# Cross-attention with a feed-forward layer: Q, K, V and O pieces on four column tiles, and one value step of three moved ahead of a score visit

## The diff under test

Q, K, V and O pieces that lie between score visits are issued as four matmuls on column tiles of 32, in place of one matmul of 128 columns. The Q and K pieces inside the feed-forward stretch of the loop's iterations keep the full array. Value step 9 now stands right behind the first transposes of x, and value step 25 right behind the first V piece for the next batch, ahead of a score visit, where all three of a group stood behind it. The same is done with steps 7 (first iteration) and 12, 17 and 28 (last iteration), where no dense piece stands between the scores.

```diff
+            def strips(n):
+                return [slice(k * (P // n), (k + 1) * (P // n)) for k in range(n)]
+
-            def project_q(t, to):
+            def project_q(t, to, n=1):
                 for c in range(CT):
-                    last = nc.tensor.matmul(to, wq[:, c, t * P:(t + 1) * P], xnT[:, c, :],
-                                            start=(c == 0), stop=(c == CT - 1))
+                    for k in strips(n):
+                        last = nc.tensor.matmul(to[k, :], wq[:, c, t * P:(t + 1) * P][:, k], xnT[:, c, :],
+                                                start=(c == 0), stop=(c == CT - 1))
...
             def project_v(i, to):
                 for kk, kc in enumerate(V_PIECES[i]):
                     for c in range(CT):
-                        last = nc.tensor.matmul(to[:, kk * D:(kk + 1) * D], ctx_s[:, c, kc * P:(kc + 1) * P],
-                                                wv[:, c, :], start=(c == 0), stop=(c == CT - 1))
+                        for k in strips(4):
+                            last = nc.tensor.matmul(to[k, kk * D:(kk + 1) * D], ctx_s[:, c, kc * P:(kc + 1) * P][:, k],
+                                                    wv[:, c, :], start=(c == 0), stop=(c == CT - 1))
...
             def project_o(a, c, to):
                 for m in range(2):
-                    last = nc.tensor.matmul(to[:, m * D:(m + 1) * D],
-                                            attnT[:, c, (2 * a + m) * P:(2 * a + m + 1) * P], wo[:, c, :],
-                                            start=(c == 0 and m == 0), stop=(c == CT - 1 and m == 1),
-                                            skip_group_check=True)
+                    tokens = attnT[:, c, (2 * a + m) * P:(2 * a + m + 1) * P]
+                    for k in strips(4):
+                        last = nc.tensor.matmul(to[k, m * D:(m + 1) * D], tokens[:, k], wo[:, c, :],
+                                                start=(c == 0 and m == 0), stop=(c == CT - 1 and m == 1),
+                                                skip_group_check=True)
...
                         project_o(0, c, bank[1])
+                else:
+                    values(n, 7)
                 for e in range(19, 22):
                     scores(n, e)
-                values(n, 7)
                 if not first:
+                    values(n, 7)
                     pe.wait_ge(o_taken, 2 * p + 1)
...
                     transpose_x(0, bank[0])
+                values(n, 9)
                 for e in range(25, 28):
                     scores(n, e)
-                for j in range(9, 12):
+                for j in range(10, 12):
                     values(n, j)
...
                     transpose_x(1, bank[0])
+                else:
+                    values(n, 12)
                 for e in range(30, 32):
                     scores(n, e)
-                for j in range(12, 15):
+                for j in range(13 if last else 12, 15):
                     values(n, j)
...
-                    project_k(0, bank[0])
+                    project_k(0, bank[0], 4)
...
-                if not last:
-                    project_q(0, bank[1])
+                if last:
+                    values(n, 17)
+                else:
+                    project_q(0, bank[1], 4)
                 for e in range(41, 44):
                     scores(n, e)
-                for j in range(17, 20):
+                for j in range(18 if last else 17, 20):
                     values(n, j)
...
-                    project_k(3, bank[1])
+                    project_k(3, bank[1], 4)
...
                     project_v(0, bank[0])
+                values(n, 25)
                 for e in range(57, 60):
                     scores(n, e)
-                for j in range(25, 28):
+                for j in range(26, 28):
                     values(n, j)
...
                     project_v(1, bank[0])
+                else:
+                    values(n, 28)
                 for e in range(62, 64):
                     scores(n, e)
-                for j in range(28, 31):
+                for j in range(29 if last else 28, 31):
                     values(n, j)
```

More of the change, by code:

```diff
@@ L295, in transpose_x, with project_k @@
                 last.then_inc(tx_ready, 1)
-            def project_q(t, to):
+            def strips(n):
+                return [slice(k * (P // n), (k + 1) * (P // n)) for k in range(n)]
+            def project_q(t, to, n=1):
                 for c in range(CT):
-                    last = nc.tensor.matmul(to, wq[:, c, t * P:(t + 1) * P], xnT[:, c, :],
-                                            start=(c == 0), stop=(c == CT - 1))
+                    for k in strips(n):
+                        last = nc.tensor.matmul(to[k, :], wq[:, c, t * P:(t + 1) * P][:, k], xnT[:, c, :],
+                                                start=(c == 0), stop=(c == CT - 1))
                 last.then_inc(q_ready, 1)
-            def project_k(i, to):
+            def project_k(i, to, n=1):
                 half, t = divmod(i, CT)
                 for c in range(CT):
-                    last = nc.tensor.matmul(to, wk[:, c, t * P:(t + 1) * P], ctx_s[:, c, half * S:(half + 1) * S],
-                                            start=(c == 0), stop=(c == CT - 1))
+                    for k in strips(n):
+                        last = nc.tensor.matmul(to[k, :], wk[:, c, t * P:(t + 1) * P][:, k],
+                                                ctx_s[:, c, half * S:(half + 1) * S],
+                                                start=(c == 0), stop=(c == CT - 1))
                 last.then_inc(k_ready, 1)
@@ L493, in iteration @@
                     pe.wait_ge(q_lo, 2 * n + 3)
-                    project_q(1, bank[1])
+                    project_q(1, bank[1], 4)
                     scores(n, 44)
@@ L497, in iteration @@
                     pe.wait_ge(q_lo, 2 * n + 4)
-                    project_k(1, bank[1])
+                    project_k(1, bank[1], 4)
                 elif last:
@@ L541, in iteration @@
                     pe.wait_ge(k_lo, 4 * n + 6)
-                    project_k(2, bank[1])
+                    project_k(2, bank[1], 4)
                 for e in range(48, 51):
```

## The program it belongs to

```python
x = x + xattn(layernorm(x), ctx, mask)
x = x + ffn(layernorm(x))

# xattn, with q, k, v split in 16 heads
q, k, v = h @ Wq.T + bq, ctx @ Wk.T + bk, ctx @ Wv.T + bv
attn = softmax(einsum('bhnd,bhtd->bhnt', q, k) / 4 + mask)
out = einsum('bhnt,bhtd->bhnd', attn, v) @ Wo.T + bo

# ffn, with binarised weights alpha * sign(w)
h = gelu(einsum('bsd,hd->bsh', x, bw1) + b1, approximate=False)
out = einsum('bsh,dh->bsd', h, bw2) + b2
```

## Baseline

| what | value |
| --- | --- |
| median of 3 runs | 781.79 us (781.09 to 782.67) |
| profiled execution, its own time | 782.75 us |
| its span in the trace | 781.0 us |
| TensorE matmul (PE) busy | 746.1 us, 96% |
| TensorE weight load (PEld) busy | 378.3 us, 48% |
| ScalarE (ACT) busy | 601.3 us, 77% |
| VectorE (DVE) busy | 465.6 us, 60% |
| granted TensorE clock | 0.99 of full speed |

### Profiler output for the unedited kernel

The page is one execution under the profiler, slowest core; times in us unless marked ns, Lnnn a source line. Parts: engine busy times, 40 slices in busy tenths (PEclk is TensorE's granted clock), DMA queues, the critical chain, the costliest instruction groups (busy, mean ns, idle before and its releaser), DMA issues.

```text
span 781.0 us, 13576 instructions
## 1 busy us (share of the span) xinstructions
PE 746.1 (96%) x4626; PEld 378.3 (48%) x4626; DVE 465.6 (60%) x936; ACT 601.3 (77%) x679; POOL 16.9 (2%) x21
## 2 busy tenths in 40 slices
PE   9899899999999999999999999999999999988895
PEld 6633244364434734347443554437444473433485
DVE  5451376357844587357772677635884468625775
ACT  3389678967888688885888778886788868899763
POOL 0000000000000000000000000000000000000000
PEclk9899999999999999999999999999999999999998
DMA  9993489334891368603894248923587037861001
GB/s 272 172 224 86 86 198 168 90 52 130 169 172 43 54 171 186 154 16 67 182 192 107 38 126 173 152 75 54 141 198 145 0 54 187 179 159 43 1 1 56
DMA packets 42190, 93.15 MB, mean 119 GB/s; under 512 B 10928, under 2 KB 23728, under 8 KB 38832
## 3 DMA queue, kind: packets, MB, share of 16 engines
q1 hardware_dynamic: 42032, 92.52, 53.8%
q10 hardware_dynamic: 128, 0.26, 0.3%
HBM read 38.21 MB, written 4.19 MB: 54 GB/s over the span
## 4 chain that ended last, share of the span: by engine, by line
issue 96%; PE 2%; DVE 1%; POOL 0%; ACT 0%; POOLq 0%; ACTq 0%
PE slot L372 1%; PE bank L383 1%; POOL rstd L281 0%; PE slot L383 0%; DVE ctx_s L898 0%; DVE x_parts L1025 0%; DVE ctx_s L1045 0%; DVE ctx_s L1056 0%; POOLq L283 0%; ACT hf L753 0%; DVE h_parts L1039 0%; ACT h_parts L760 0%; PE bank L328 0%; ACT x_parts L747 0%; POOLq L281 0%
## 5 line engine op out<-in xcount | busy, mean ns | idle before, releaser
L743 ACT ACTIVATE probs<-slot 128x1024 f32<-128x1024 f32 x512 | 488.3, 1027 | 76.7 <-PE slot L348 56.5
L359 PE MATMUL bank<-probs,v_aug 128*32 128x512 f32 x2048 | 241.1, 599 | 1.5 <-DVE k_split L929 1.5
L348 PE MATMUL slot<-q_stack,k_stack 64*128 64x512 f32 x1024 | 191.8, 456 | 20.6 <-ACT probs L743 17.3
L348 PEld LDWEIGHTS slot<-q_stack,k_stack 64*128 64x128 f32 x1024 | 84.1, 186 | 172.0 <-ACT probs L743 128.7
L359 PEld LDWEIGHTS bank<-probs,v_aug 128*32 128x32 f32 x2048 | 56.6, 109 | 125.3 <-issue 99.3
L753 ACT ACTIVATE hf<-slot,b_s,alpha 128x512 f32<-128x512 f32 x64 | 49.1, 777 | 34.7 <-DVE h_parts L1034 28.3
L372 PE MATMUL slot<-x_parts,w_sign 128*128 128x512 f32 x256 | 72.3, 414 | 0.7 <-DVE x_parts L1025 0.7
L313 PE MATMUL bank<-wv,ctx_s 128*128 128x256 f32 x256 | 67.4, 403 | 0.0
L383 PEld LDWEIGHTS slot<-w_sign,h_parts 128*128 128x128 f32 x448 | 58.7, 188 | 5.5 <-DVE h_parts L1034 2.2
L383 PE MATMUL slot<-w_sign,h_parts 128*128 128x256 f32 x448 | 61.3, 284 | 0.0
L306 PE MATMUL bank<-ctx_s,wk 128*128 128x512 f32 x112 | 53.7, 601 | 1.6 <-DVE q_split L922 0.9
(11 more groups left out here) (125 smaller groups left out, 558.3 us busy)
## 6 DMA issues: line engine op xcount, KB each, us to landing
k_stack<-k_split SPq DMA_DIRECT2D x200, 128.0 KB, 4.6
q_stack<-q_split SPq DMA_DIRECT2D x252, 64.0 KB, 2.8
stage<-in_mask SPq DMA_DIRECT2D x16, 512.0 KB, 4.1
xnT<-in_mask SPq DMA_DIRECT2D x16, 512.0 KB, 5.6
ctx_s<-in_ctx_t SPq DMA_DIRECT2D x7, 1024.0 KB, 5.0
k_stack<-k_split SPq DMA_DIRECT2D x112, 64.0 KB, 2.3
xn<-in_x SPq DMA_DIRECT2D x9, 512.0 KB, 3.5
y<-in_x SPq DMA_DIRECT2D x7, 512.0 KB, 4.6
```

Source lines behind the costliest of these rows:

```text
L348: last = nc.tensor.matmul(slot[e % 3][:, a * S:(a + 1) * S], k_stack[ROWS * a:ROWS * (a + 1), p, kc * P:(kc + 1) * P], q_stack[ROWS * a:RO ...
L359: last = nc.tensor.matmul(bank[g % 2][32 * h:32 * h + 32, :], v_aug[:, kc, g % 2, (g // 2) * GH + h, :], probs[:, e % 8, (h % 2) * S:(h % ...
L743: nc.scalar.activation(probs[:, e % 8, :], slot[e % 3][:], ACT.Exp, scale=SCALE).then_inc(exp_done, 1)
```

## A guess before measuring

The prediction took TensorE, busy 96% of the span, to bound the attention part. Tiles 4.9 us, moved steps 9.8 us and first and last iterations 2 us, less 2 us, gave -14.7 us: 767 us, range 759 to 776.

## Measured

Faster: a run takes 2.5% less time than it did.

| | before | after |
| --- | --- | --- |
| median | 782.17 us (781.09 to 782.67, 4 runs) | 762.42 us (761.64 to 763.06, 4 runs) |
| ratio | | 0.975, 95% interval 0.9734 to 0.9765 |
| span of the profiled execution | 781.0 us | 760.6 us |
| PE busy | 746.1 us, 96% | 739.2 us, 97% |
| ACT busy | 601.3 us, 77% | 597.1 us, 79% |

A forecast was written before the change was run, and what follows sets the result against it.

The forecast's parts named there:

- The two loop steps: Value steps moved behind the transposes and the one-block V piece fill TensorE's waits for ScalarE: 9.8 us over seven iterations.
- The tiles: Q, K, V and O pieces between scores, cut in four: 0.07 us saved at each of 70 visits, 4.9 us.
- the first weight load: At the start of each visit between scores: nothing hides it, taken as the source of the 0.07 us saved.
- 2 us off: Deduction from the summed gain for visits where ScalarE then sets the pace: 2 us.
- The first and last iterations: Holes of the same kind there, filled by moved value steps, may bring an estimated 2 us.
- The feared case: 256-column pieces paced by instructions, 0.43 us a pass: 82 us more, about 849 us; slower had chance 0.08.
- the right sign: In a value step, the four loads of a pass end within 0.13 us, said to speak against instruction pacing.

## Afterwards

### Why the prediction was right in direction and 5 us too cautious

**The main cause: a value step fills the wait for ScalarE.** TensorE waited for a free score slot wherever only four transposes, a one-block V piece or nothing lay between two score visits. With the steps moved and every piece on the full array, an inner iteration took 90.60 us instead of 92.27 us; with the tiles alone it took 92.13 us, and with both 90.44 us. The waits booked at the scores fell from 17.3 to 5.2 us. When half of each exponential was left out, so that ScalarE was no longer late, the same moves gained nothing in an inner iteration (88.88 against 88.84 us): they pay there by the waits they fill.

How much they pay can be read from the timeline. The third score of a visit waits until ScalarE has exponentiated the third score of the visit before, and the value steps stand behind it. Here is the stretch around step 9, from its first score to the next visit, before and then after:

```profile
319.36 1.03 PE L348 MATMUL slot<-q_stack,k_stack 64*128 64x512 f32 x6
...
323.23 2.78 PE L359 MATMUL bank<-probs,v_aug 128*32 128x512 f32 x24
325.94 0.73 PE L348 MATMUL slot<-q_stack,k_stack 64*128 64x512 f32 x4
```
```profile
309.64 0.98 PE L356 MATMUL slot<-q_stack,k_stack 64*128 64x512 f32 x6
...
313.52 1.92 PE L367 MATMUL bank<-probs,v_aug 128*32 128x512 f32 x16
315.37 0.73 PE L356 MATMUL slot<-q_stack,k_stack 64*128 64x512 f32 x4
```

Before, three value steps behind the third score took 2.71 us from start to start; after, two take 1.85 us. The difference of 0.86 us is the whole gain of the stretch, which took 6.59 us and takes 5.73 us: the moved step now runs inside the wait. The stretch around step 25 gains the same 0.86 us.

The move also frees buffers for ScalarE earlier. The next two exponentials write to the probabilities that step 9 reads, and before they waited 0.70 us for it; after, sixteen exponentials run without such a pause:

```profile
324.37 1.94 ACT L743 ACTIVATE probs<-slot 128x1024 f32<-128x1024 f32 x2 [0.70 <-PE bank L359]
```
```profile
304.45 15.23 ACT L761 ACTIVATE probs<-slot 128x1024 f32<-128x1024 f32 x16 [1.26 <-PE slot L356]
```

Before, this pause held up no score: the next one started right behind the value steps, at 325.94 us, without a wait. That the buffers alone would have gained nothing is read from this trace; no run had more of them.

**The two loop steps, forecast at 9.8 us in seven iterations, brought about 12.0 us in them.** Each of steps 9 and 25 brought 0.86 us in each iteration (14 x 0.86). The prediction held a step to be worth the hole that it fills: 0.83 us less 0.14 us for a change of tile shape behind the transposes, and 0.71 us behind the one-block V piece. Both holes were read too small. The wait behind the transposes was taken from the idle column, 0.42 + 0.41 us. The starts tell more: the scores there start at 320.98, 321.89 and 322.81 us, so 0.91 us apart, while undisturbed scores start 0.33 us apart; the hole was 2 x 0.58 = 1.16 us. A matmul of 0.50 us overlaps its neighbour when nothing waits, and its own tail hid 0.17 us of each wait. Behind the V piece the three scores took 1.88 us from start to start, against 0.90 us undisturbed, a hole of 0.98 us. So both holes had room for the step, and it brought its own 0.86 us. The change of tile shape does cost 0.14 us, as a run with half of the exponentials measured (a step alone takes 1.00 us, one in a group some 0.86 us), but it falls into the wait: after the change, 0.30 us of wait are left behind the transposes, by the starts of the scores, and 0.22 us behind the V piece.

The Trainium skill, TensorEngine Tiling (Array Packing), Key Properties, says that a change of tiling mode drains TensorE. The trace agrees, at 0.14 us for one more change around a value step; where the V piece ahead has the same four tiles, the step starts 0.89 us after the start of a piece whose columns alone take 0.86 us, so almost nothing is lost.

**The tiles, forecast at 70 visits of 0.07 us or 4.9 us, brought about 1.3 us.** The saving per visit was right: a V piece of 1024 columns takes 1.93 us on tiles and 1.99 us on the full array, and with half of the exponentials left out nine visits saved 0.55 us in each inner iteration. The prediction put it down to the first weight load, which fits: in the runs with half of the exponentials the second pass of a V piece starts 0.32 us behind the first on the full array and 0.24 us on tiles, later passes 0.21 to 0.22 us apart on both. What failed is the step from a shorter visit to a shorter kernel. Six exponentials, 0.94 us apart, take ScalarE about 5.7 us, and the first six scores of an inner iteration took 5.73 us with tiles and without; with half of the exponentials TensorE went through them in 5.56 us, and in 5.50 us on tiles. So ScalarE sets the pace in such stretches, and the next scores waited out the 0.06 us. Only 0.14 us of the 0.55 us came through in the kernel with tiles alone, which took 0.9993 of the time before (0.9979 to 1.0008). The prediction took 2 us off for this; it should have been about 3.6. The 1.3 us are 6 x 0.14 us and an estimated 0.5 us in the first iteration, where four more pieces are cut. An earlier first score may belong to the tiles too: it came at 28.1 to 28.6 us in the four kernels with tiles and at 28.9 to 30.1 us in the four without. Why is open.

**The first and last iterations: 2 us forecast beside the seven, about 3.7 us found.** Steps 9 and 25 of the last iteration, which the seven leave out, brought 0.86 us each. Put back, steps 12, 17 and 28 cost 1.7 us in the last iteration, and step 7 costs 0.25 us in the first: there ScalarE sets the pace, and the wait moved to the next visit (0.42 and 0.41 us behind step 7 in the timeline after).

**Not in the prediction: the clock.** In the profiled execution before, the granted clock was 0.50, the level of 1.2 GHz, in two stretches of the first iteration, of 6.8 and 3.4 us; after, in one of 3.4 us. The windows view of before and of after:

```profile
28.30:35.10 6.80, 6.15 (x18) 4.17 (x20) 1.62 (x4) 2.88 (x4) 0.00 (x0) 0.50 1.06 178
52.20:55.60 3.40, 3.12 (x14) 0.88 (x18) 0.32 (x1) 2.98 (x4) 0.00 (x0) 0.50 0.90 278
```
```profile
29.40:32.80 3.40, 3.40 (x34) 1.52 (x28) 0.41 (x3) 2.21 (x3) 0.00 (x0) 0.50 1.05 147
```

The stretch at 52.2 us began in the last of three waits for ScalarE (0.75, 0.33 and 0.42 us); two value steps in it took 3.10 us instead of 1.92. In all, the difference in half-clock stretches is about 2.8 us of the 20.4 us between the two spans. The sum: 12.0 + 3.7 + 1.3 + 2.8 us, and 0.7 us of an earlier first score, make 20.5 us. How much of the clock's part is owed to the change is open: three waits of 0.58, 0.41 and 0.41 us in the last iteration of the kernel before brought no half-clock stretch, and with the moves alone the profiled execution had no half-clock stretch before its end, though TensorE sat idle 2.70 us ahead of the first iteration, much as in the kernel before. Without that part and the earlier start the change is worth about 17 us. The executions say nearly the same: with steps 9 and 25 and the tiles alone, 762.78 us at a mean clock of 0.997, beside 778.62 us for the kernel before at 0.997; these 15.8 us and the 1.9 us of the four steps left out there make 17.7 us, the earlier start included.

That the time fell as near as 5 us to the forecast is in part luck. The tiles, less the 2 us taken off, were forecast 1.6 us too high, which made up for part of the 3.9 us by which the moved steps were forecast too low; the remaining 3.5 us, the clock and the earlier first score, were not in the forecast at all.

**The feared case did not come.** Had the 256-column pieces been paced by their instructions, at 0.43 us a pass, a V piece of eight passes would have taken about 3.4 us; it took 1.93 us with 32 matmuls and 32 weight loads. That the four weight loads of a pass of a value step ended within 0.13 us in the kernel before, though each takes about 0.11 us, was the right sign. The Trainium skill, TensorEngine Tiling (Array Packing), Key Properties, says that different tiles load weights and multiply in parallel; the trace agrees with that 0.13 us.

### What to carry to other kernels

Where two engines take turns, look for the visits in which the feeding engine has too little to do until the other frees a buffer, and move there a part of the work that stands behind; this is worth the moved work's own time, as long as the hole, read from the distance of starts and not from the idle column, has room for it and for a change of tile shape. A shorter visit counts only where its engine sets the pace: compare it with the other engine's work for the same buffers (here about 5.6 us of TensorE and 5.7 us of ScalarE for six scores) before multiplying a saving by the number of visits.

### What the runs showed of the hardware

- Four column tiles of 32 did no harm to a projection that fills the whole array: with 32 matmuls in place of 8 a V piece took 1.93 us in place of 1.99.
- The half-clock stretches differ between executions of one kernel. Thirteen executions of the kernel before on one chip took 778.05 to 783.42 us; the four at a mean granted clock of 0.997 took 778.05 to 778.79 us, and the one at 0.990 took 783.42 us. A difference of a few microseconds between two single profiles of this kernel can be the clock alone.
